# Attention heads: products of probabilities and values on four column tiles instead of two

### What is the reference?

```python
scores = jnp.einsum('bhqd,bhkd->bhqk', q, k) * scale
causal = jnp.triu(jnp.ones((s, s), dtype=bool), k=1)
scores = jnp.where(causal, jnp.float32(-jnp.inf), scores)
attn = jax.nn.softmax(scores, axis=-1)
out = jnp.einsum('bhqk,bhkd->bhqd', attn, v)
```

### Which lines change?

The products of even key blocks go to column tiles 0 and 32 (sequences 0 and 1), those of odd key blocks to tiles 64 and 96; blocks are issued in pairs (0, 1), (2, 3), (5, 6), and block 4, issued alone, is cut into two halves of its queries, one for each side. Block 7 stays alone. VectorE then copies the even half out (64 rows, 1024 columns) and adds the odd half to 896 of the columns (the first 128 queries have no odd block).

```diff
+        even_kept = PerSlot(sem("even_kept"), 1, lead=0)
-                def pv(s, kt):
-                    if kt == 0:
+                def pv(s, *kts):
+                    if 0 in kts:
                         pe.wait_ge(v_staged.sem, v_staged.after(s))
                         if s > 0:
                             pe.wait_ge(kept.sem, kept.after(s - 1))
-                    for n, (k, i, tiles) in enumerate(pieces):
-                        if k != kt:
-                            continue
-                        at = first[kt] + i - kt
-                        for b in range(B):
-                            pe.wait_ge(exped.sem, exped.step(s, B * n + b + 1))
-                            last = nc.tensor.matmul(bank[6 + i // 4][b * STRIP:(b + 1) * STRIP, (i % 4) * P:(i % 4 + tiles) * P],
-                                                    Vu[:, s % 2, b, kt, :], PT[:, b, at:at + tiles, :].rearrange("p a n -> p (a n)"),
-                                                    start=(kt == 0), stop=(i + tiles == kt // 4 * 4 + 4 and kt % 4 == 3),
-                                                    skip_group_check=True, tile_position=(0, b * STRIP))
-                    if kt == NC - 1:
+                    for g4 in range(2):
+                        for kt in kts:
+                            for n, (k, i, tiles) in enumerate(pieces):
+                                if k != kt or i // 4 != g4:
+                                    continue
+                                parts = [(i, tiles, kt % 2)] if kt != 4 else [(4, 2, 0), (6, 2, 1)]
+                                for b in range(B):
+                                    pe.wait_ge(exped.sem, exped.step(s, B * n + b + 1))
+                                    for i0, m, side in parts:
+                                        at = first[kt] + i0 - kt
+                                        o = (side * B + b) * STRIP
+                                        last = nc.tensor.matmul(bank[6 + g4][o:o + STRIP, (i0 % 4) * P:(i0 % 4 + m) * P],
+                                                                Vu[:, s % 2, b, kt, :], PT[:, b, at:at + m, :].rearrange("p a n -> p (a n)"),
+                                                                start=(kt < 2), stop=(i0 + m == 4 * g4 + 4 and kt % 4 > 1),
+                                                                skip_group_check=True, tile_position=(0, o))
+                    if NC - 1 in kts:
                         last.then_inc(pv_ready.sem, 1)
...
                     if before:
-                        pv(s - 1, 5)
+                        pv(s - 1, 5, 6)
                     score_t(s, 1)
                     if more:
                         score(s + 1, 1)
                     score_t(s, 2)
-                    if before:
-                        pv(s - 1, 6)
                     score_t(s, 3)
...
-                    pv(s, 0)
+                    pv(s, 0, 1)
                     score_t(s, 8)
                     if more:
                         score(s + 1, 6)
-                    pv(s, 1)
                     score_t(s, 9)
                     if more:
                         score(s + 1, 7)
-                    pv(s, 2)
                     score_t(s, 10)
-                    pv(s, 3)
+                    pv(s, 2, 3)
                     score_t(s, 11)
                     if more:
                         turn_max(s + 1)
                     pv(s, 4)
-                for kt in range(5, NC):
-                    pv(AH - 1, kt)
+                pv(AH - 1, 5, 6)
+                pv(AH - 1, 7)
...
-                    nc.vector.tensor_copy(OT[:, s % 2, :], PS[0:B * STRIP, 6:8, :].rearrange("p a n -> p (a n)")).then_inc(kept.sem, 1)
+                    even, odd = [PS[o:o + B * STRIP, 6:8, :].rearrange("p a n -> p (a n)") for o in (0, B * STRIP)]
+                    nc.vector.tensor_copy(OT[:, s % 2, :], even).then_inc(even_kept.sem, 1)
+                    dve.wait_ge(even_kept.sem, even_kept.after(s))
+                    nc.vector.tensor_tensor(OT[:, s % 2, P:], OT[:, s % 2, P:], odd[:, P:], ALU.add).then_inc(kept.sem, 1)
```

### What did one profiled run look like?

One profiled execution on the slowest core, in us unless ns is written; L12 is line 12 of the kernel. 1 busy time (PEld: TensorE's weight loads), 2 busy tenths in 40 slices (PEclk: granted clock), 3 DMA queues, 4 the chain that ended last, 5 costly groups with the idle time before them and its releaser, 6 DMA issues. The chain is left out here.

```text
span 2894.4 us, 57606 instructions
## 1 busy us (share of the span) xinstructions
PE 2640.3 (91%) x17050; PEld 1919.3 (66%) x17115; DVE 1715.6 (59%) x4191; ACT 1463.3 (51%) x4184; POOL 1033.7 (36%) x3036
## 2 busy tenths in 40 slices
PE   3899999999999999999999969995899996999998
PEld 3688888888888888888888835553333333565555
DVE  3666766667666766667666625543666664454432
ACT  1576777667767767777677621110444442111111
POOL 2355665556556556556565511101000000000100
PEclk7899999999999999999999969997899998999999
DMA  1112112121121121111211130001222223322322
GB/s 41 41 46 50 46 38 50 46 50 39 46 49 46 39 50 46 47 42 46 49 46 39 35 110 1 0 1 21 40 45 45 45 37 95 51 44 30 57 42 41
DMA packets 295956, 125.04 MB, mean 43 GB/s; under 512 B 120944, under 2 KB 290544, under 8 KB 295632
## 3 DMA queue, kind: packets, MB, share of 16 engines
q1 hardware_dynamic: 295632, 121.22, 19.0%
HBM read 80.46 MB, written 23.72 MB: 36 GB/s over the span
## 5 line engine op out<-in xcount | busy, mean ns | idle before, releaser
L1094 DVE SCALAR_TENSOR_TENSOR dr_conv<-PS,dr_cw,dr_conv 128x256 f32<-128x256 f32 x1185 | 571.3, 482 | 266.2 <-ACT dr_conv L940 235.9
L1232 PE MATMUL PS<-Xc,dr_Wp 128*128 128x262 f32 x1584 | 443.9, 403 | 38.9 <-DMA dr_cw<-in_conv_w 34.2
L1232 PEld LDWEIGHTS PS<-Xc,dr_Wp 128*128 128x128 f32 x1584 | 273.4, 192 | 76.1 <-DMA dr_cw<-in_conv_w 35.8
L940 ACT ACTIVATE dr_conv<-PS,dr_cw 128x256 f32<-128x256 f32 x395 | 191.0, 484 | 206.6 <-PE PS L1232 206.6
L2081 ACT ACTIVATE at_PT<-PS 128x512 f32<-128x512 f32 (+3 forms) x384 | 170.0, 488 | 172.3 <-PE PS L2001 134.3
L848 POOL TENSOR_TENSOR dr_Db<-dr_Db,dr_Dm 32x14 f32<-32x14 f32 (+6 forms) x896 | 228.8, 255 | 71.0 <-POOL dr_Dm L844 0.3
L844 POOL TENSOR_TENSOR dr_Dm<-dr_Db 32x14 f32<-32x14 f32 (+6 forms) x896 | 224.5, 251 | 82.0 <-DMA dr_Db<-dr_am 21.5
L2100 DVE TENSOR_REDUCE at_mx<-PS 128x1 f32<-128x128 f32 (+7 forms) x256 | 180.6, 751 | 119.9 <-PE PS L1974 119.9
L319 POOL TENSOR_TENSOR n_rstd<-n_rstd,half 128x4 f32<-128x4 f32 x16 | 16.9, 1056 | 647.4 <-DVE n_rstd L278 647.4
L2339 PE MATMUL PS<-XT,ex_W 128*128 128x512 f32 x512 | 230.8, 593 | 0.0
L2397 ACT ACTIVATE do_sg<-PS 128x512 f32<-128x512 f32 x80 | 47.7, 596 | 317.8 <-PE PS L2339 317.8
(11 more groups left out here) (265 smaller groups left out, 6027.6 us busy)
## 6 DMA issues: line engine op xcount, KB each, us to landing
dr_am<-dr_AM SPq DMA_DIRECT2D x64, 256.0 KB, 2.3
dr_Tm<-dr_t SPq DMA_DIRECT2D x64, 256.0 KB, 2.9
dr_Xm<-dr_x SPq DMA_DIRECT2D x64, 256.0 KB, 3.4
do_cwB<-do_cw_rows SPq DMA_DIRECT2D x64, 256.0 KB, 8.2
dr_Wp<-in_L_W_qkv SPq DMA_DIRECT2D x96, 64.0 KB, 1.9
at_qs<-at_QP SPq DMA_DIRECT2D x96, 64.0 KB
at_ks<-at_QP SPq DMA_DIRECT2D x96, 64.0 KB
ex_W<-in_w SPq DMA_DIRECT2D x16, 256.0 KB, 5.4
```

The lines of the kernel that those rows point to most:

```text
L940: nc.scalar.activation(conv[:, kind, hh::2, :], bank[i % 2][:, 0:B * CW].rearrange("p (b n) -> p b n", b=B)[:, :, 0:P], ACT.Copy, scale=cw ...
L1094: ins = nc.vector.scalar_tensor_tensor(out, src[:, :, j:j + P], cw[:, hh, kind, j:j + 1], out, ALU.mult, ALU.add)
L1232: last = nc.tensor.matmul(bank[i % 2][:, 0:B * CW].rearrange("p (b n) -> p b n", b=B), Wp[:, k, kind, hh, :], Xc[:, (c + 2) % NC, k, :, :] ...
```

### How long did it take before?

| | before |
|---|---|
| median of 3 runs | 2892.72 us (2887.66 to 2892.94) |
| profiled execution: its own time, its span | 2896.3 us, 2894.4 us |
| attention matmuls of probabilities and values (L2017) | 768 records, 150.2 us busy, from 2050.6 us to 2410.8 us |
| TensorE, VectorE, ScalarE busy in 2150 to 2250 us | 93.72, 61.65, 49.60 us of 100 |
| granted TensorE clock there | 1.00 |

### Faster or slower?

Run time stayed within half a per cent, up by 0.5%.

The changed kernel is slower: 2904.66 us median (2900.85 to 2915.99, 6 runs) against 2892.7 us, a ratio of 1.005 with a 95% interval of 1.003 to 1.007.

The account below looks back on a forecast made before the run. Each attention head was taken as bound by a ring through VectorE's maxima, not by TensorE. About -0.6 us a head, -9 us over 15 heads, and about 3 us more from the last made -12 us: 2881 us, range 2865 to 2903.

Parts of the forecast that it names:

- the addition: VectorE's add over 896 columns after the copy-out: about 1.1 us a head, all on the attention ring.
- a sum of about -0.6 us a head: Net forecast change per attention head, products against VectorE's added work; -9 us over 15 heads.
- the shorter products: Probabilities times values on four column tiles: -1.6 us a head together, perhaps 0.15 us more from block 6 beside block 5.
- the addition would delay the maxima: VectorE's 1.1 us of added work after the copy-out delays row maxima, then scores, then the merged product.
- Four column tiles do stream side by side: Products of blocks 0 and 1 together were to need about the same 1.9 us as block 0 alone before.
- The rival by which only two tiles stream at once: Products save nothing, VectorE's extra work costs about 0.9 us a head, ending near 2906 us; no separate chance given.
- The last head: No scores beside it; its products, less VectorE's extra work, were to give about 3 us more.
- the ring: Each head's dependent chain: scores, row maxima on VectorE, split, transposition, copy, next head's exponentials; taken as the limit.

### Why was the prediction wrong?

**What the slowdown is.** The added VectorE addition holds back the row maxima; TensorE then waits 1.38 us a head for them, and in most heads the granted clock falls to half for about 3.4 us soon after. A head with such a fall took 23.63 us against 23.21 us before, a head without took 22.42 us. With six matmuls of constants put into just that wait, the clock stayed at 1.00 in 13 of the 14 heads ahead of the last, the usual head took 22.43 us, and the kernel's median was 2886.78 us against 2904.36 us for the changed kernel in another session (0.9985 and 1.0037 of the kernel before). The same six matmuls in another place left the falls, and the kernel took 2914.30 us. With the addition left out there was neither the wait nor, up to the last head, a fall, and a head took 21.17 us.

**The step that failed.** The forecast was 2881 us, from a sum of about -0.6 us a head: the shorter products -1.75, the addition +1.1. Every duration in it was taken at the full clock, which the attention stage had kept before (1.00). The sum itself said that the addition would delay the maxima "then the scores", so that TensorE would stand idle there for about the length of the addition; it did not ask what idleness does to TensorE's clock. That missing term measured 23.63 - 22.42 = +1.21 us a head, and more in the two heads in which VectorE also divides (27.88 and 27.78 us at a mean clock of 0.82, where such a head without a fall took 24.42 us with the wait filled and 24.67 us before). It explains most of the miss and not all: with the wait filled the kernel was still only 0.9985 of the kernel before (0.9968 to 1.0002), where the forecast was 0.996.

**What held.** Four column tiles do stream side by side: 16 records of blocks 0 and 1 took 1.91 us in the kernel with the wait filled, where eight records of block 0 took 1.91 us before. The rival by which only two tiles stream at once, which would have ended near the measured time, is therefore not why it is slower. The Trainium skill, in "TensorE: Matmul & The Clock Gate", section "Part 3: Packing small matmuls — row/col tiling", says that matmuls on different column tiles overlap and gives 2.38 times for three; this case's trace agrees, at twice the matmuls (1.9 times the columns) in the same time for four tiles against two.

**Sizes.** The addition took 1.09 us, forecast 1.1; with the clock held it costs 1.12 us a head when put in alone and 22.43 - 21.17 = 1.26 us beside four tiles. The shorter products gave -2.04 us a head, forecast -1.75. Without falls the head is 0.79 us shorter, forecast 0.6, and the first to the last copy-out, which takes in the last head, became 10.5 us shorter with the wait filled; the forecast was 9 over 15 heads and about 3 for the last. The last head gave 14.20 - 11.68 - 1.09 = 1.4 us, forecast 3.

**The rest of the loss.** In the profiled executions 9.7 us of the loss lie between the first and the last copy-out, and 4.9 us behind the last, 1.09 of them the last addition. In the 110 us after the last copy-out the granted clock was 0.91 before and 0.84 in both profiles of the changed kernel. In the runs the way from the last copy-out to the end went with that clock: 482.9 to 483.9 us at 0.91 (before, without the addition, with the addition alone), 486.3 and 486.4 us at 0.89 and 0.86 with the wait filled by six and by ten matmuls, 488.0 to 488.9 us at 0.84. What sets the clock there was not isolated. The start of the stage differed by +5.1 us in one profile of the changed kernel and by -1.6 us in the other, with the same code ahead of it, so that part is no effect of the change.

### What carries over to other kernels?

When a change adds work to the ring that TensorE waits on, look for the place where TensorE will now stand still and put a price on its clock there: durations from a profile in which the clock was 1.00 hold only while it stays so. Compare heads of the same kernel with and without a fall, since their difference is the price without any run. If a wait can't be shortened, work moved into that very wait may keep the clock; here it did, and as much work elsewhere in the head did not.

### What was not expected of the hardware?

Extra matmuls made the attention stage faster: 1.47 us of useless work in each of 15 heads, 22 us in all, went into waits, and the way from the first to the last copy-out became 351.50 - 331.32 = 20.2 us shorter. And the wait does not bring a fall every time: in the changed kernel's head of 22.42 us TensorE waited 1.38 us in the same place and the clock stayed at 1.00 (timeline of the changed kernel):

```profile
2126.19 0.44 PE L1971 MATMUL PS<-at_ks,at_qs 99*128 99x512 bf16 x2 [1.38 <-DVE at_mx L2102]
```

In both profiles of the changed kernel the spared head follows one with a longer fall than the usual heads have (25.22 and 25.21 us, mean clock 0.86). Nor is a long wait enough: in the kernel without the addition TensorE waited 2.34 us for VectorE before the transposition in each of the two heads in which VectorE also divides, and no fall came, while with the addition and the wait behind it filled the same wait of 2.34 us went with a fall in one of the two:

```profile
2292.57 1.00 PE L1983 MATMUL PS<-ident,at_mp 128*3 128x128 bf16 x15 [2.34 <-DVE at_mp L2115]
```

Why one head is spared, and what else before the wait matters, stays open.
